# Second layer: squares of the queries in float32r halves, plain last tap, new orders of work

**Profiler page.** One profiled execution on the slowest core, in us unless ns is written; L12 is line 12 of the kernel. 1 busy time (PEld: TensorE's weight loads), 2 busy tenths in 40 slices (PEclk: granted clock), 3 DMA queues, 4 the chain that ended last, 5 costly groups with the idle time before them and its releaser, 6 DMA issues. The chain is left out here.

```text
span 2710.5 us, 37238 instructions
## 1 busy us (share of the span) xinstructions
PE 2585.7 (95%) x12200; PEld 2091.0 (77%) x12200; DVE 1824.9 (67%) x2006; ACT 1959.7 (72%) x2152; POOL 1784.8 (66%) x781
## 2 busy tenths in 40 slices
PE   6999999999999999999999999996699999999995
PEld 5777787777878778787787877784578888888884
DVE  6666666666676665756666666662898888888861
ACT  4767767777776777767777676764378888888873
POOL 3768777687776868778687786866154646464633
PEclk9999999999999999999999999998799999999997
DMA  4323323332223423225233242231101010101000
GB/s 109 79 70 94 85 62 92 76 103 77 70 77 73 121 60 87 77 62 130 48 98 80 62 108 70 78 86 49 60 16 63 31 62 31 62 31 62 31 32 31
DMA packets 56145, 189.36 MB, mean 70 GB/s; under 512 B 8099, under 2 KB 10406, under 8 KB 56102
## 3 DMA queue, kind: packets, MB, share of 16 engines
q1 hardware_dynamic: 56102, 188.80, 25.8%
HBM read 54.55 MB, written 33.55 MB: 33 GB/s over the span
## 5 line engine op out<-in xcount | busy, mean ns | idle before, releaser
L899 POOL TENSOR_TENSOR p_l<-p_f,p_u 128x1024 fp32r<-128x1024 f32 x512 | 1228.7, 2408 | 410.3 <-ACT p_u L571 409.3
L695 DVE TENSOR_REDUCE neg_max<-slot 128x1 f32<-128x1024 f32 x512 | 612.1, 1220 | 325.8 <-PE slot L383 323.7
L566 ACT ACTIVATE p_f<-slot 128x1024 f32<-128x1024 f32 x512 | 524.7, 1025 | 333.4 <-PE slot L411 328.8
L571 ACT CAST p_u<-p_f 128x1024 fp32r<-128x1024 f32 x512 | 537.8, 1050 | 16.3
L425 PE MATMUL av<-p_u,v_on 128*128 128x512 f32 x1024 | 332.6, 406 | 5.9 <-ACT rec L579 3.3
L409 PE MATMUL slot<-qry,key 128*128 128x512 f32 x1024 | 323.9, 397 | 1.4 <-DVE qry L703 1.4
L430 PE MATMUL av<-p_l,v_on 128*128 128x512 f32 x1024 | 321.7, 395 | 2.6 <-POOL p_l L899 2.6
L427 PE MATMUL av<-p_u,v_lo 128*128 128x512 f32 x1024 | 322.6, 396 | 0.0
L411 PE MATMUL slot<-qry,key 128*128 128x512 f32 x1024 | 321.0, 394 | 0.0
L1522 DVE SCALAR_TENSOR_TENSOR conv<-y_pad,tap,conv 128x1024 f32<-128x1024 f32 x224 | 288.2, 1287 | 38.6 <-ACT conv L1313 31.0
L383 PE MATMUL slot<-key,qry 128*128 128x512 f32 x1024 | 296.9, 394 | 4.4 <-DVE v_lo L687 3.1
(11 more groups left out here) (189 smaller groups left out, 4953.3 us busy)
## 6 DMA issues: line engine op xcount, KB each, us to landing
qry<-qk_u SPq DMA_DIRECT2D x128, 256.0 KB, 4.8
key<-qk_u SPq DMA_DIRECT2D x128, 256.0 KB, 3.7
key<-qk_l SPq DMA_DIRECT2D x64, 256.0 KB, 5.1
qry<-qk_l SPq DMA_DIRECT2D x64, 256.0 KB, 3.7
yt<-in_x SPq DMA_DIRECT2D x16, 1024.0 KB, 4.8
layer_out<-yt SPq DMA_DIRECT2D x16, 1024.0 KB, 4.1
y_in<-layer_out SPq DMA_DIRECT2D x16, 1024.0 KB, 4.8
out<-res SPq DMA_DIRECT2D x16, 1024.0 KB, 4.0
```

Of the source, the lines that this page charges most:

```text
L566: nc.scalar.activation(p_f[:, g % WHOLE_RING, :], src[:], ACT.Exp, scale=SCALE).then_inc(it.free, 1)
L571: nc.scalar.copy(p_u[:, g % RING, :], p_f[:, g % WHOLE_RING, :]).then_inc(p_u_ready, 1)
L695: nc.vector.tensor_reduce(neg_max[:, i:i + 1], src[:], AX.X, ALU.max, negate=True).then_inc(it.free, 1)
L899: nc.gpsimd.tensor_tensor(p_l[:, g % RING, :], p_f[:, g % WHOLE_RING, :], p_u[:, g % RING, :].bitcast(F32), ALU.subtract).then_inc(p_l_rea ...
```

**Timings so far.**

| what | value |
|---|---|
| time, median of 3 runs | 2713.43 us (2713.05 to 2715.2) |
| the profiled execution | 2712.18 us, span 2710.5 us |
| PE, DVE, ACT, POOL busy, whole span | 95%, 67%, 72%, 66% |
| in 2330 to 2430 us (second layer) | 99.7%, 88.1%, 83.5%, 57.3% |
| granted TensorE clock in that stretch | 1.00 (of the full 2.4 GHz) |
| from one image to the next (first matmul of the sums of squares) | 2323.35 to 2368.79 us, 45.44 us |
| start of one float32r matmul of 512 columns to the next, inside a product | 0.23 us |

**Task.**

```python
x = x + depthwise_conv3x3(x) + conv_b
xw = windows(pad(x), 15)                 # 15 x 15 windows
q, k, v = split(xw @ wqkv.T + bqkv)      # 8 heads of 32
q = softplus(q / max(sqrt(sum(q * q)), 1e-12))
k = softplus(k / max(sqrt(sum(k * k)), 1e-12))
kv, ksum = einsum(k, v) * SCALE, sum(k) + 1e-6
x = x + (q @ kv) / (q @ ksum)
out = x + ((x @ wfc1.T + bfc1) @ wfc2.T + bfc2)
```

**Modification.** The squares of the queries, `q_w`, are rounded to `sq_u` by VectorE, GpSimd makes `sq_l = q_w - sq_u`, and the sums take two float32r matmuls per half tile. The last tap of the second channel tile, eight pieces that went straight into the window order, is one whole instruction into `x1`, and ScalarE reorders it as it does the first tile. The orders of products, and of work on ScalarE, VectorE and GpSimd, are changed.

```diff
-             ("mlp", 1), ("num", 0), ("den", 1), ("num", 1), ("norm", 0), ("state", 0), ("norm", 1), ("state", 1),
+             ("mlp", 1), ("num", 0), ("den", 1), ("num", 1), ("norm", 0), ("state", 0), ("state", 1), ("norm", 1),
              ("state", 2)]
...
             def square_sums(sl, b, t):
-                pe.wait_ge(q_f_ready, 2 * CT * b + 2 * t + 2)
+                pe.wait_ge(sq_l_ready, CT * b + t + 1)
...
                 for n in halves:
-                    mm = nc.tensor.matmul(o[:, n], head_ones[:], q_w[:, t, n], start=True, stop=True)
+                    nc.tensor.matmul(o[:, n], head_ones_r[:], sq_u[:, t, n], start=True, stop=False)
+                for n in halves:
+                    mm = nc.tensor.matmul(o[:, n], head_ones_r[:], sq_l[:, t, n], start=False, stop=True)
...
             def upper_x1(b, p, sl, t):
-                act.wait_ge(tapped[t], (8, TAPS)[t] * (b + 1))
-                if t == 0:
-                    if needed(CT * (b - 1) - 1):
-                        act.wait_ge(x2_ready, CT * (b - 1) - 1)
-                    for image_, windows in orders(x1[:], x1w[p][:, t, :]):
-                        nc.scalar.copy(windows, image_).then_inc(ordered, 1)
-                    act.wait_ge(ordered, ORDERS * (b + 1))
+                act.wait_ge(tapped[t], 8 * (b + 1))
+                if needed(CT * (b - 1) + t - 1):
+                    act.wait_ge(x2_ready, CT * (b - 1) + t - 1)
+                for image_, windows in orders(x1[:, t, :], x1w[p][:, t, :]):
+                    nc.scalar.copy(windows, image_).then_inc(ordered, 1)
+                act.wait_ge(ordered, ORDERS * (CT * b + t + 1))
...
         ScalarE, image(b):
                 if not first:
                     q_exp_(b - 1, 0)
+                    q_soft(b - 1, 0)
                 copy_kv(sl, b, 1)
                 if not first:
                     q_exp_(b - 1, 1)
-                    q_soft(b - 1, 0)
                 copy_kv(sl, b, 3)
-                k_square(sl, b)
                 if not first:
                     q_soft(b - 1, 1)
+                k_square(sl, b)
                 q_parts(sl, b, 0)
-                if not last:
-                    begin_conv(b + 1, 1)
                 k_rnorm(b)
                 q_parts(sl, b, 1)
                 if not first:
                     log_den(sl, b, 0)
+                if not last:
+                    begin_conv(b + 1, 1)
+                if not first:
                     reciprocal(sl, b, 0)
+                if not early:
+                    reorder(sl, b - 1, 0)
                 k_exp(b)
                 if not early:
-                    reorder(sl, b - 1, 0)
                     reorder(sl, b - 1, 1)
+                k_soft(b)
                 if not first:
                     log_den(sl, b, 1)
                     reciprocal(sl, b, 1)
-                k_soft(b)
+                q_ln_norm(sl, b, 0)
                 if not last:
                     upper_x1(b + 1, 1 - p, sl, 0)
-                q_ln_norm(sl, b, 0)
-                if not last:
                     upper_x1(b + 1, 1 - p, sl, 1)
+                if not first:
+                    upper_x2(b, 0)
+                q_ln_norm(sl, b, 1)
                 if not last and not nearly:
                     pad(b + 2, 0)
-                q_ln_norm(sl, b, 1)
-                if not last and not nearly:
                     pad(b + 2, 1)
                     begin_conv(b + 2, 0)
                 q_rnorm(b, 0)
+                if not first:
+                    upper_x2(b, 1)
                 q_rnorm(b, 1)
-                if not first:
-                    upper_x2(b, 0)
-                    upper_x2(b, 1)
...
         VectorE:
+            def upper_square(b, t):
+                dve.wait_ge(q_f_ready, 2 * CT * b + 2 * t + 2)
+                if needed(CT * (b - 1) + t + 1):
+                    dve.wait_ge(q_ln, CT * (b - 1) + t + 1)
+                nc.vector.tensor_copy(sq_u[:, t, :], q_w[:, t, :]).then_inc(sq_u_ready, 1)
...
                 k_norms(b)
                 if not last:
+                    convolve(b + 1, 0, (7,))
+                k_normalise(b)
+                if not last:
                     convolve(b + 1, 1, (0,))
-                k_normalise(b)
-                split_v(sl, b)
+                upper_square(b, 0)
+                upper_square(b, 1)
...
-                    convolve(b + 1, 1, (6,))
-                    last_tap(b + 1, 1 - p)
+                    convolve(b + 1, 1, (6, 7))
                 tables(sl, b, 0)
                 tables(sl, b, 1)
+                if not last and not nearly:
+                    convolve(b + 2, 0, (0,))
                 tables(sl, b, 2)
                 if not last and not nearly:
-                    convolve(b + 2, 0, (0, 1))
+                    convolve(b + 2, 0, (1,))
...
         GpSimd:
+            def lower_square(b, t):
+                pool.wait_ge(sq_u_ready, CT * b + t + 1)
+                nc.gpsimd.tensor_tensor(sq_l[:, t, :], q_w[:, t, :], sq_u[:, t, :].bitcast(F32),
+                                        ALU.subtract).then_inc(sq_l_ready, 1)
...
             def image(b, p, sl, first=False, early=False, last=False, nearly=False):
+                lower_square(b, 0)
+                lower_square(b, 1)
                 if not first:
                     add_attention(sl, 1 - p, 0)
                     add_attention(sl, 1 - p, 1)
...
                 normalise_q(b, 0)
+                if not first:
+                    lower_x2(b, 0)
                 normalise_q(b, 1)
                 if not first:
-                    lower_x2(b, 0)
                     lower_x2(b, 1)
```

More of the change, by code:

```diff
@@ L1066, in layer1 @@
         y_pad = sb("y_pad", [P, CT, SIDE + 2, SIDE + 2])
-        x1 = sb("x1", [P, N])
+        x1 = sb("x1", [P, CT, N])
         x1w = [sb("x1wa", [P, CT, N]), sb("x1wb", [P, CT, N])]
@@ L1078, in layer1 @@
         kv, ks = sb("kv", [P, CT * NW, P]), sb("ks", [P, CT * NW, P])
+        sq_u, sq_l = sb("sq_u", [P, CT, N], F32R), sb("sq_l", [P, CT, N], F32R)
+        head_ones_r = sb("head_ones_r", [P, P], F32R)
         x2 = sb("x2", [P, CT, N])
@@ L1107, in layer1 @@
         waited, bias_split = sem("l1_waited"), sem("l1_bias_split")
+        sq_u_ready, sq_l_ready = sem("l1_sq_u_ready"), sem("l1_sq_l_ready")
         tapped = [sem("l1_tapped0"), sem("l1_tapped1")]
@@ L1303, in pad @@
                 if needed(8 * b):
-                    act.wait_ge(tapped[t], (8, TAPS)[t] * b)
+                    act.wait_ge(tapped[t], 8 * b)
                 nc.scalar.copy(y_pad[:, t, 1:SIDE + 1, 1:SIDE + 1], image_view(y_in[:, t, :])).then_inc(padded, 1)
             def begin_conv(b, t):
-                earlier = TAPS * b if t == 0 else 8 * (b + 1)
+                earlier = 8 * b if t == 0 else 8 * (b + 1)
                 if needed(earlier):
@@ L1517, in convolve @@
                     else:
[L1518 to L1521, removed]
+                        dve.wait_ge(tapped[t], 8 * b + n)
+                    if n == 7 and needed(ORDERS * (CT * (b - 1) + t + 1)):
+                        dve.wait_ge(ordered, ORDERS * (CT * (b - 1) + t + 1))
+                    to = x1[:, t, :] if n == 7 else conv[:]
                     nc.vector.scalar_tensor_tensor(
@@ L1525, in convolve @@
                         op1=ALU.add).then_inc(tapped[t], 1)
[L1527 to L1540, removed]
             def copy_kv(sl, u):
@@ L1637, in _ @@
             nc.vector.tensor_tensor(w_l[:], w_f, w_u[:].bitcast(F32), ALU.subtract).then_inc(w_split, 1)
-            convolve(0, 1, range(7))
-            last_tap(0, 0)
+            convolve(0, 1, range(8))
             dve.wait_ge(mlp_made, 1)
             dve.wait_ge(consts, 1)
+            nc.vector.tensor_copy(head_ones_r[:], head_ones[:]).then_inc(bias_split, 1)
             for m in range(CT):
@@ L1653, in _ @@
             dve.wait_ge(w_split, 7)
-            dve.wait_ge(bias_split, 3)
+            dve.wait_ge(bias_split, 4)
             dve.sem_inc(w_ready, 1)
@@ L1658, in image @@
             def image(b, p, sl, first=False, early=False, last=False, nearly=False):
-                if not last:
-                    convolve(b + 1, 0, (2,))
                 copy_kv(sl, 0)
                 if not last:
-                    convolve(b + 1, 0, (3, 4))
+                    convolve(b + 1, 0, (2, 3))
                 copy_kv(sl, 2)
                 if not last:
-                    convolve(b + 1, 0, (5, 6))
+                    convolve(b + 1, 0, (4, 5))
                 copy_kv(sl, 4)
                 if not last:
-                    convolve(b + 1, 0, (7,))
+                    convolve(b + 1, 0, (6,))
+                split_v(sl, b)
                 k_norms(b)
                 if not last:
+                    convolve(b + 1, 0, (7,))
+                k_normalise(b)
+                if not last:
                     convolve(b + 1, 1, (0,))
-                k_normalise(b)
-                split_v(sl, b)
```

(2 more changed lines are left out.)

**Estimate beforehand.** The prediction took TensorE to wait for a 9.8 us chain from norm 0 to the keys, period hardly below 45.4 us; keys 0.8 to 1 us later over some 14 images add 12 us, giving 2725 us, range 2708 to 2738.

**Effect.** Run time stayed within half a per cent, up by 0.27%.

| | before | after |
|---|---|---|
| time, median of 7 runs | 2714.88 us (2713.05 to 2722.76) | 2723.30 us (2722.13 to 2723.71) |
| the profiled execution | 2712.18 us, span 2710.5 | 2723.5 us, span 2721.8 |
| PE, DVE, ACT, POOL busy, us | 2585.7, 1824.9, 1959.7, 1784.8 | 2564.0, 1824.7, 1985.0, 1864.2 |
| mean period of 12 images in the loop | 45.47 us | 46.12 us |

The ratio is 1.0027, 95% interval 1.0016 to 1.0039: slower by about 0.3%. The period is read from the first subtraction of x1_l in each image (before 2054.66 to 2600.30 us, after 2058.13 to 2611.56 us, over 12). Between the two profiled executions lie 11.3 us: 3.5 us of lag up to the first of these images, 12 x 0.65 = 7.8 us in the loop, and nothing behind it, for from the last of these subtractions to the end of the span it is 110.2 us in both.

The account below looks back on a forecast made before the run.

Parts of the forecast that it names:

- TensorE's saving: Second layer, sums of squares: TensorE loses about 1.6 us of work an image, 25 us in all, if nothing else holds it.
- a serial chain of 9.8 us: Second layer, norm 0 to the next image's keys: TensorE waits for 9.8 us, so the period hardly falls below 45.4 us.
- GpSimd's `lower_x2` ahead of the second `normalise_q` and ScalarE's `k_soft` ahead of `log_den` 1: Second layer, new GpSimd and ScalarE orders: keys come 0.8 to 1 us later, +12 us over some 14 images.
- VectorE's copies fit in its idle time: Second layer, VectorE: the two copies for the split squares fit in its idle time.
- Little at the ends: Ends of the layer: little is added there to the +12 us of some 14 images.

**Why the prediction was right, and where a step of it failed.**

**Main cause.** The kernel became slower because two loops of dependences in the second layer are now longer than an image was before (45.47 us), and TensorE waits for both, so the work that it saves shortens nothing. The loop through VectorE and ScalarE (begin of a convolution, first tap, third table unit, further taps and copies, sums of the key squares, ScalarE's row of work, begin of the next convolution) takes 46.1 us and sets the period, 46.12 us. (A table unit is the work with which VectorE takes one slot of `kv` and `ks` out of PSUM.) Right behind lies a second loop: TensorE's work from the keys to the sums of squares (35.7 us), then the chain through the logarithm, the reorderings and casts of x1 and the last subtraction to the next keys (10.0 us). With the third table unit put back ahead of the first tap the period fell to 45.73 us, the sum of these two. So of the 0.65 us lost an image, 0.39 come from that one exchange on VectorE and 0.26 from the chain, which is 10.0 us where it was 9.7 to 9.8. Which of the other new orders lengthened the chain was not tested alone. Over the 12 images measured the loss is 7.8 us. Another 3.5 us were lost up to the first of them, and 1.2 of these are there at the layer's very first subtraction of x1_l (1912.45 and 1913.62 us), a point that lies between 1911.77 and 1913.62 us in all the kernels measured here. What lost the rest was not tested.

**TensorE's saving is real and worth nothing in time: right.** It was put at 1.6 us an image and 25 us in all. The sums of the first tile fell from 1.80 us to 1.01, and TensorE's busy time by 21.7 us (2585.7 to 2564.0 us). With the split squares alone, all orders as before, the kernel took 2717.9 us against 2713.7: no gain. Before, the keys began 0.05 or 0.13 us after the last x1_l was made, though no row showed an idle TensorE. The changed kernel, where TensorE does stand and wait for x1_l, has the same 0.05 or 0.13 us.

**The period cannot fall below about 45.4 us, since a serial chain of 9.8 us leads from norm 0 (the first tile's sums of squares) to the keys: right, and 0.2 us too short.** With the other loop out of the way the chain measured 9.99 us: the sums and the step to ScalarE took 1.21 us, not 1.13, and ScalarE waits 0.18 us between the logarithm and the reordering. That this chain binds is shown by halving its last subtraction with the other loop shortened: 1.08 us less an image, 2699.6 us.

**What lengthens the period is GpSimd's `lower_x2` ahead of the second `normalise_q` and ScalarE's `k_soft` ahead of `log_den` 1, by 0.8 to 1 us an image: wrong.** The lateness was there as counted: reciprocal 1 ended 37.0 us after the keys (35.3 before), and the second weighting waited 0.85 us for it. But with both orders put back the period stayed 46.13 us. And with both left as changed and only the third table unit put back, ScalarE came early enough to wait 0.63 us for norm 0. Where both were put back, the wait for the second `normalise_q` was replaced by one of 0.91 us for VectorE's k_in, and the 1.50 us that ScalarE waits for the sums of the key squares stayed. ScalarE was late because VectorE was, and VectorE because its third table unit stood behind a tap that waits 4.22 us. That exchange was in the diff and in none of the prediction's steps. So it was luck that direction and size fitted (2725 us forecast, 2723.3 measured): the forecast added 12 us for two orders to which the runs put none of the 0.65 us an image. Both orders put back together with the third table unit were not run.

**VectorE's copies fit in its idle time: right in the changed kernel.** The two take 1.29 us together (2321.52 to 2322.81 us), lie outside VectorE's part of the loop, and are followed by 0.85 and 4.2 us in which it waits for ScalarE. The new orders without the split squares were slower still (2728.35 us), since the float32 sums end later and the chain hangs on them. In the old orders copies, subtractions and shorter sums together left the period 0.25 us longer; what the copies alone cost was not measured.

**Little at the ends: right for this pair, by luck.** Behind the last image's first subtraction it took 110.2 us in both kernels; among the variants it was 108.9 to 120.2 us. Ahead of the images counted 3.5 us were lost.

The Trainium skill, page "SBUF — State Buffer", section "Summary: rules for kernel authors", says that when VectorE has two SBUF inputs while a GpSimd operation reads SBUF, the second one to issue blocks until the first finishes. The trace of the kernel with the squares alone, where the period grew by 0.25 us, agrees: the 0.23 us `knw` product of two SBUF tiles took 0.69 us behind a running GpSimd subtraction and ended 0.09 us after it, while the taps, which read `conv` in PSUM, kept their 1.29 us.

**What to carry to other kernels.**

A wait placed in an engine's program order delays everything behind it, also work that was ready: before exchanging two operations, ask what the one moved forward waits for (here 4.2 us), and who needs the one moved back. When several loops are nearly equal, shortening one shows nothing: the halved subtraction was worth 0 or 1.1 us an image depending on one other order, so close the loops from the trace by adding busy stretches until the sum is the period, and test a cut in each alone and in both. TensorE can be 99.7% busy and taking work from it still gain nothing: look how long ahead of its next product the last operand was made (here 0.05 to 0.13 us).

**What the runs showed of the hardware.**

Behind the first subtraction of the last image the kernels took from 108.9 to 120.2 us, and most of the difference is the granted clock. In the changed kernel TensorE stands there for 11.8 us and then for 6.2 us, waiting for GpSimd and ScalarE. The 40 products of the last denominators that follow took 7.44 us at a mean clock of 0.76, and the 40 of the numerators 5.67 us at 1.00. With two of the orders put back the same products, after the same two waits, took 10.87 and 10.84 us at 0.50, the lower of the clock's two levels. That kernel reached this end 1.7 us earlier (first subtraction of the last image at 2609.90 and not 2611.56 us) and ended 8.3 us later. One and the same kernel varies in this way too: of 19 runs of the kernel before on one chip, 16 took 2710.0 to 2714.9 us at a mean clock of 0.980 to 0.982, and three took 2719.6 to 2721.6 us at 0.977 to 0.978. No trace of these runs is kept, so it is not shown that they lost their time at this end. So a gain in the loop of 0.4 us an image can be hidden by what happens behind it, and the period tells more of a change than the total does.
